# State-space steps taken in pairs: one product of 2048 columns in place of two of 1024

## The chip, the core and the metric

The kernel runs on one core of a Trainium2 chip. A core has five engines that run side by side and wait for one another through semaphores: TensorE (PE, matrix products), VectorE (DVE), ScalarE (ACT), GpSimd (POOL) and SyncE (SP, which here only issues DMAs). The metric is the device time of one execution in microseconds (us), lower is better.

## What is computed

The program is a network of two layers on an input of 4 images, 512 channels and 64 x 64 = 4096 positions. Only the state-space (mamba) part of layer 0 is touched by the change. Cut down to it:

```python
xn = layer_norm(group_norm(x))                     # LayerNorm 1, over the 512 channels
for chunk of 128 channels (4 of them):             # each a sequence of 4096 steps in time
    xc = silu(conv4(in_proj(chunk)) + conv_b)      # 256 inner channels
    dt_rows, B, C = x_proj(xc)                     # 16 values of B and 16 of C at each time
    dt = softplus(dt_proj(dt_rows) + b)
    for s in range(16):                            # 16 states of each inner channel
        h[s] = exp(dt * A[:, s]) * h[s](t - 1) + (dt * xc) * B[s]
        y += h[s] * C[s]
    ym = out_proj((y + D * xc) * silu(z)) + skip * chunk
x1 = x + proj(layer_norm(ym)) + proj_b             # LayerNorm 2, residual
```

The attention layer that follows (from about 8300 us on) is the same in both kernels.

## The kernel before

**Tiling.** The stage `mamba_stage` works on blocks of T = 512 time steps. One group (index `g`, 128 of them) is one chunk of 128 channels of one image over 512 time steps. The 256 inner channels and the 16 states are laid out so that one step `s` (0 to 15) holds 128 partitions x `NM` = 2 x 512 columns: partitions 0 to 63 have states 0 to 7 and partitions 64 to 127 have states 8 to 15, and `s % 2` chooses the half of the channels (`f`). So steps `2 kk` and `2 kk + 1` use the same two rows of B and the same two rows of C. The loop body is eight groups (`CH`), two images times four chunks. `c = ch % 4` is the chunk; work that belongs to the whole image block hangs on certain chunks.

**One step.** ACT makes the decay factors `dA[:, m]` = exp(dt A) for m = 0, 1 (`decay`, line 704) in PSUM. `dA` has a single buffer, so the decay of step n and half m waits until the scan of step n - 1 and half m is done. DVE multiplies u = dt xc by the row of B (`drive`, line 796, 1024 columns, B spread over the partitions by a matmul into the PSUM bank `bB`), and runs two scans of 512 columns, `tensor_tensor_scan` (line 814), which are the recurrence in time. For the steps in `POOL_STEPS` = (3, 6, 8, 15) the product with B is done by POOL instead (line 946). POOL multiplies the states by the row of C (`weigh`, line 956, 1024 columns), and PE adds the results into `yp` (`total`, line 564). There are `HR` = 4 buffers of `h` and of `hc`, so the scans of step n wait until `weigh` has done step n - 4.

**Order by hand.** Each engine has its own program, in which the work for the next group is placed at certain steps s of the present one: on ACT the convolution's SiLU at s = 3 (`inner`, 659), the copy of B and C rows at 5 (`rows`, 667), the exponential of dt at 8 (`exp_part`), its rounding term at 9 (`one_part`), the logarithm at 10 (`ln_part`, 691) and the gate's SiLU at 12 (`gate`, 697). SiLU and Ln each need a table of their own, and the table of Exp has to be loaded again before the next decay. On DVE the gated sum of the group before stands at s = 3 (`gated`, 826), its output at 6 (`out`, 831), `positive` (838) at 10, and the means and residuals of the two LayerNorms (`centre` 785, `post` 845) at 14 and 15. On POOL `rounded_off` (926) stands at 8, and `step_size` (dt, 932) and `step_input` (u, 937) behind the product of step 10. SP then copies dt and u twice into `dt2` and `u2` with four DMAs of 256 KB each (`twice`, line 408), because both partition halves need them. The next group's first decay waits for `dt2`, its first `drive` for `u2`.

In DVE's body `drive` of step s + 1 is issued ahead of the scans of step s:

```python
if s < NS - 1:
    if s + 1 not in POOL_STEPS:
        drive(n + 1, s + 1, ch, g)
elif after:
    drive(n + 1, 0, ch + 1, g + 1)
scans(n, s, ch, g, i % PAIRS * CH + ch)
```

Of the kernel before, what the change touches and what calls it, by code (L numbers as in the profile page):

```python
# [20 lines left out]
HR = 4  # L21
# [4 lines left out]
CSTEPS = 2 * CPAIRS  # L26
POOL_STEPS = (3, 6, 8, 15)
POOL_AT = (0, 4, 6, 13)
# [198 lines left out]
def mamba_stage(nc, io, k, x1, cd):  # L227

    x = io["x"]
# [8 lines left out]
    with ExitStack() as ctx:  # L240
# [12 lines left out]
        sq = [sb(f"sq{j}", [P, KT, T]) for j in range(2)]  # L253
# [11 lines left out]
        bq = sb("bq", [P, len(POOL_STEPS), T])  # L265
        hc = [sb(f"hc{j}", [P, NM, T]) for j in range(HR)]
# [17 lines left out]
        u_ready, dt_ld, u_ld = sem("u_ready"), sem("dt_ld"), sem("u_ld")  # L284
# [38 lines left out]
        def q_no(what, i, rel):  # L323
# [4 lines left out]
        SPREAD_PE = {2: 2, 4: 3, 5: 4, 7: 5, 9: 6, 11: 7, 13: 8, 15: 9}  # L328
# [3 lines left out]
        YG_DVE, OUT_DVE, REL_DVE, EP_DVE, EQ_DVE = 3, 6, 10, 14, 15  # L332
        LOST_POOL, DT_POOL, U_POOL, ROWS_POOL = 8, 10, 10, 11
        SCALED1_POOL, SCALED2_POOL, HALO_IN_POOL, HALO_OUT_POOL = 1, 4, 7, 12
        TOTAL = [[], [(1, NS - 2), (1, NS - 1)], [], [(0, 0), (0, 1)], [], [(0, 2), (0, 3)]] + [
            [(0, t - 2)] for t in range(6, NS)]
        ND = NS - len(POOL_STEPS)

        def by_dve(s):
            return sum(t not in POOL_STEPS for t in range(s))  # L340
# [24 lines left out]
        def _(sp):  # L365
# [8 lines left out]
            def load_xr(i, j):  # L374
                sp.wait_ge(x_st, 16 * (2 * i + j))
                sp.dma_start(xr[:, :, :], block_of(x, i, j)).then_inc(xr_ld, 16)
# [28 lines left out]
            def twice(to, src, done):
                for m in range(NM):
                    for half in range(2):
                        sp.dma_start(to[half * HALF:(half + 1) * HALF, :, m, :],
                                     src[m * HALF:(m + 1) * HALF, :, :]).then_inc(done, 16)

            def dt_twice(g, q):
                sp.wait_ge(dt_ready, g + 1)
                twice(dt2[q], dt, dt_ld)

            def u_twice(g, q):
                sp.wait_ge(u_ready, g + 1)
                twice(u2[q], u, u_ld)

            def body(i, first, last):
                for ch in range(CH):  # L420
# [4 lines left out]
                    if ch % KT == 0 and not first:  # L425
                        store(i - 1, j, i, ch - 1)
                        if j:
                            load_xr(i, 0)
                        else:
                            load_xr(i - 1, 1)  # L430
# [8 lines left out]
                    if after:  # L439
                        dt_twice(g + 1, 1 - q)  # L440
                        u_twice(g + 1, 1 - q)
                        c_load(g + 1, 1 - q, 0)
                        b_load(g + 1, 1 - q)

            load_xn(0, 0)
            sp.dma_start(xr[:, :, :], block_of(x, 0, 0)).then_inc(xr_ld, 16)
# [4 lines left out]
            b_load(0, 0)  # L451
            dt_twice(0, 0)
            u_twice(0, 0)
            bodies(sp, body)
            store(BODIES - 1, 0, BODIES - 1, CH - 1)
            load_xr(BODIES - 1, 1)
# [5 lines left out]
        def _(pe):  # L462
# [86 lines left out]
            def spread(g, kk, q):  # L549


                s = 2 * kk - 3
                need(pe, dbx_ready, ND * g + by_dve(s + 1) if kk > 1 else ND * (g - 1) + by_dve(s + NS + 1))
                mm(bB[kk % 2][:, :], k["sel"][:, kk, :], dbc[q][:, :], start=True, stop=True).then_inc(B_ready, 1)  # L554
# [6 lines left out]
            def total(g, s):  # L561
                need(pe, hc_ready, NS * g + s + 1)
                for m in range(NM):
                    ins = mm(yp[m * HALF:(m + 1) * HALF, s % 2, :], k["both"][:, :], hc[s % HR][:, m, :],  # L564
                             start=False, stop=(s >= NS - 2))
                ins.then_inc(hc_used, 1)

            def body(i, first, last):
                for ch, s, before, after in steps(first, last):
                    g = CH * i + ch  # L570
                    if after and s == CONV_PE:
                        for m in range(NM):
                            conv(i, ch + 1, m)
                    if after and s == XPROJ_PE:
# [3 lines left out]
                    for back, t in TOTAL[s]:  # L578
                        if before or not back:
                            total(g - back, t)  # L580
                    kk = SPREAD_PE.get(s, -1)
                    if 0 <= kk < NPAIR:
                        spread(g, kk, ch % 2)
                    elif kk >= NPAIR and after:
                        if kk == NPAIR:
                            pe.wait_ge(P_free, p_no("xproj", i, ch + 1) + 1)
                        spread(g + 1, kk - NPAIR, 1 - ch % 2)
# [19 lines left out]
            for kk in range(2):  # L607
                spread(0, kk, 0)
            gate(0, 0)
            bodies(pe, body)  # L610
            for s in range(2):
                total(NG - 1, NS - 2 + s)
# [1397 lines left out]
```

## Time and profile before

| | us |
|---|---|
| three runs: median (lowest to highest) | 11161.97 (11160.57 to 11168.61) |
| the profiled execution, its own time | 11163.01 |
| its span, first to last instruction | 11161.3 |
| DVE busy in the span | 9380.1 (84%) |
| PE busy | 9223.0 (83%) |
| POOL busy | 7987.1 (72%) |
| ACT busy | 6684.2 (60%) |

The profile is one execution. Its busy shares are averages over two stages: the state-space stage takes some 8300 us of the span, and the attention stage the rest, with other limits. A group of instructions is named by its line in the kernel, engine and operation, output and inputs. "Idle before" is the time that the engine stood still just ahead of the instruction, with the one that released it behind an arrow.

### The profile page before, as it was taken

How to read it: one execution, taken by the hardware profiler on the slowest of the kernel's cores; microseconds unless marked ns; L12 is line 12 of the kernel's file. 1: busy time of each engine (PE TensorE's matmuls, PEld its weight loads, DVE VectorE, ACT ScalarE, POOL GpSimd, SP SyncE). 2: the span in 40 equal slices, each digit the busy share in tenths (PEclk: the TensorE clock that was granted, in tenths of full speed). 3: DMA queues.
4: the chain of work that ended last, by engine and by line, in shares of the span. 5: the costliest groups of instructions: out<-in, count | busy, mean ns of one | idle time of the engine just before them, and what ended most of it. 6: DMA issues, size and time to landing. Idle time of an engine off the chain costs nothing. (4 is left out here: it accounts for less than half of the span.)

```text
span 11161.3 us, 125264 instructions
## 1 busy us (share of the span) xinstructions
PE 9223.0 (83%) x28836; PEld 3747.7 (34%) x28836; DVE 9380.1 (84%) x9102; ACT 6684.2 (60%) x10154; POOL 7987.1 (72%) x4118
## 2 busy tenths in 40 slices
PE   3788888888888888888888888888868999999997
PEld 1222222222222222222222222222225555555554
DVE  5999899998999889999999999998966777777775
ACT  3677667666677766767667776766743333333332
POOL 2888888888888888888888888888862333333332
PEclk9899999999999999999999999999989999999998
DMA  5343433434333343343434334343330011011010
GB/s 171 84 103 90 100 96 94 108 96 102 92 95 98 92 101 92 98 105 94 103 91 103 93 92 102 92 105 98 97 93 17 25 29 28 25 29 28 25 28 20
DMA packets 525406, 902.30 MB, mean 81 GB/s; under 512 B 65400, under 2 KB 203808, under 8 KB 522400
## 3 DMA queue, kind: packets, MB, share of 16 engines
q1 hardware_dynamic: 524576, 893.08, 31.6%
q8 instruction: 296, 4.85, 0.2%
q14 instruction: 534, 4.37, 0.1%
HBM read 545.76 MB, written 75.50 MB: 56 GB/s over the span
## 5 line engine op out<-in xcount | busy, mean ns | idle before, releaser
L956 POOL TENSOR_TENSOR hc<-h,cq 128x1024 f32<-128x1024 f32 x2048 | 4801.8, 2361 | 774.2 <-DVE h L814 620.3
L704 ACT ACTIVATE dA<-dt,A 128x512 f32<-128x512 f32 x4096 | 2782.1, 687 | 2327.1 <-DVE h L814 2286.2
L814 DVE TENSOR_TENSOR_SCAN h<-dA,state,dbx 128x512 f32<-128x512 f32 x3072 | 3731.7, 1266 | 275.6 <-ACT dA L704 272.8
L564 PE MATMUL yp<-hc,both 128*64 128x512 f32 x8192 | 2253.9, 646 | 972.9 <-POOL hc L956 972.1
L796 DVE TENSOR_TENSOR dbx<-u,bB 128x1024 f32<-128x1024 f32 x1536 | 1872.0, 1219 | 348.0 <-PE bB L554 210.1
L814 DVE TENSOR_TENSOR_SCAN h<-dA,state,dbp 128x512 f32<-128x512 f32 x1024 | 1255.5, 1268 | 91.4 <-POOL dbp L946 91.4
L946 POOL TENSOR_TENSOR dbp<-u,bq 128x1024 f32<-128x1024 f32 x512 | 1207.4, 2358 | 156.4 <-DVE h L814 98.2
L564 PEld LDWEIGHTS yp<-hc,both 128*64 128x64 f32 x8192 | 451.9, 139 | 2550.6 <-POOL hc L956 1673.1
L554 PE MATMUL bB<-dbc,sel 128*128 128x512 f32 x2048 | 1299.1, 720 | 3.4 <-DVE dbx L796 3.4
L1906 POOL TENSOR_TENSOR a_X<-a_X,a_qn 128x512 f32<-128x512 f32 x128 | 208.1, 1657 | 918.8 <-PE a_bc L1280 797.7
L1916 POOL TENSOR_TENSOR a_half<-a_l 128x256 f32<-128x256 f32 x256 | 188.4, 736 | 854.2 <-DVE a_l L1777 854.2
L468 PE MATMUL bP<-xc,w_xp 128*128 128x512 f32 x512 | 361.1, 844 | 475.3 <-ACT xc L660 475.3
L554 PEld LDWEIGHTS bB<-dbc,sel 128*128 128x128 f32 x2048 | 335.7, 206 | 925.1 <-issue 739.5
L704 ACT ACT_TABLE_LOAD x382 | 490.1, 1283 | 6.7
L468 PE MATMUL bP<-xn,w_tap 128*128 128x512 f32 x1024 | 468.0, 600 | 14.8 <-ACT xn L648 9.9
L1280 PE MATMUL a_pr<-a_up,a_wo 128*128 128x512 f32 x1024 | 472.8, 605 | 3.3 <-POOL a_up L1918 3.3
L1777 DVE TENSOR_TENSOR a_l<-a_wb,a_v 128x512 f32<-128x512 f32 x512 | 328.5, 682 | 159.5 <-PE a_wb L1384 144.2
L468 PE MATMUL bQ<-xn,w_tap 128*128 128x512 f32 x1024 | 460.5, 592 | 1.0 <-ACT sq L642 1.0
L710 ACT ACTIVATE state<-h 128x2 f32 (+1 forms) x2047 | 388.9, 190 | 0.0
L559 PE MATMUL yp<-xc,ddiag 128*128 128x512 f32 x512 | 318.1, 755 | 37.4 <-DVE yg L826 36.8
L1702 DVE TENSOR_TENSOR a_prd<-a_q,a_k 128x512 f32<-128x512 f32 x512 | 337.1, 719 | 2.6 <-PE a_bg L1344 2.5
L468 PEld LDWEIGHTS bP<-xc,w_xp 128*128 128x128 f32 x512 | 111.9, 242 | 666.5 <-ACT xc L659 501.3
(244 smaller groups left out, 14393.2 us busy)
## 6 DMA issues: line engine op xcount, KB each, us to landing
cq<-cd SPq DMA_DIRECT2D x1024, 256.0 KB, 4.0
bq<-cd SPq DMA_DIRECT2D x1024, 128.0 KB, 4.2
dt<-dt SPq DMA_DIRECT2D x512, 256.0 KB, 4.4
u<-u SPq DMA_DIRECT2D x512, 256.0 KB, 4.8
xs<-in_x_dram SPq DMA_DIRECT2D x16, 2048.0 KB, 7.8
xn<-in_x_dram SPq DMA_DIRECT2D x32, 1024.0 KB, 5.4
xr<-in_x_dram SPq DMA_DIRECT2D x32, 1024.0 KB, 5.3
x<-xr SPq DMA_DIRECT2D x32, 1024.0 KB, 5.7
```

What stands on the lines that cost most here:

```text
L468: ins = mm(bank[:, :], w, v, start=(a == 0), stop=(a == last))
L554: mm(bB[kk % 2][:, :], k["sel"][:, kk, :], dbc[q][:, :], start=True, stop=True).then_inc(B_ready, 1)
L564: ins = mm(yp[m * HALF:(m + 1) * HALF, s % 2, :], k["both"][:, :], hc[s % HR][:, m, :], start=False, stop=(s >= NS - 2))
L704: A(dA[:, m, :], dt2[q][:, s % 2, m, :], ACT.Exp, scale=k["A"][:, s % 2 * NM + m, s // 2:s // 2 + 1]).then_inc(dA_ready, 1)
L710: A(kept[:, s % 2, :, s // 2:s // 2 + 1], h[s % HR][:, :, T - 1:T], ACT.Copy).then_inc(st_saved, 1)
L796: tt(dbx[b][:, :, :], u2[ch % 2][:, s % 2, :, :], bB[s // 2 % 2][:, :].unsqueeze(1).broadcast_to([P, NM, T]), ALU.mult).then_inc(dbx_ready, 1)
L814: nc.vector.tensor_tensor_scan(h[s % HR][:, m, :], dA[:, m, :], src[:, m, :], start, ALU.mult, ALU.add).then_inc(scan_done, 1)
L946: tt(dbp[:, :, :], u2[q][:, s % 2, :, :], bq[:, a, :].unsqueeze(1).broadcast_to([P, NM, T]), ALU.mult).then_inc(dbp_ready, 1)
L956: tt(hc[s % HR][:, :, :], h[s % HR][:, :, :], cq[part % 2][:, kk % CPAIRS, :].unsqueeze(1).broadcast_to([P, NM, T]), ALU.mult).then_inc(hc ...
L1280: ins = mm(bank, wt, mv, start=(a == 0), stop=(a == last))
L1702: ins = tt(prd[:, x % 2, a, :].rearrange("p (s t) -> p s t", s=NB), q[:, c, n * W:(n + 1) * W].unsqueeze(1).broadcast_to([P, NB, W]), kx[: ...
L1777: tt(l2[:, n % 2, :], wb[n % 2][:, :], v[:, c, :], ALU.mult).then_inc(wb_free, 1)
```

## The change

Steps are taken in pairs (`kk` = 0 to 7, steps `2 kk` and `2 kk + 1`), with the same bytes in the buffers.

- The product with B (`drive`) is one DVE operation of 2048 columns for both steps. It is issued behind the scans of the first step of the pair before; that of pair 0 of the next group stands behind the scans of step 15. POOL makes the products of pairs 2 and 6, in chunk c = 2 of pair 6 alone (`POOL_PAIRS`), ahead of its products with C of pairs 0 and 3 (`POOL_AT`).
- The product with C (`weigh`) is one POOL operation of 2048 columns, which waits for all four scans of the pair. `h` and `hc` have two buffers of a pair each; the scans of pair kk wait until `weigh` has done pair kk - 2. ACT saves the last state once in a pair, PE totals a pair at a time (`TOTAL`), at step 2 kk + 3.
- `rounded_off` stands on POOL ahead of the product with C of pair 4. dt and u are made in halves of 512 columns in the order dt0, u0, dt1, u1, ahead of the product with C of pair 5, and copied by 16 DMAs of 128 KB instead of 8 of 256 KB.
- The squares of LayerNorm 2 go into `xr`, the buffer of the residual, which is therefore loaded at c = 2 instead of c = 0. `post` and `centre` of the Q bank stay at step 15, those of the P bank move from step 14 to 15. The load of x waits for the squares' matmul, and the squares wait for the store.
- ACT's positions (`XC_ACT` and the rest) stay where they are.

```diff
-POOL_STEPS = (3, 6, 8, 15)
-POOL_AT = (0, 4, 6, 13)
+POOL_PAIRS = ((2, 6), (2, 6), (6,), (2, 6))
+POOL_AT = ((0, 3), (0, 3), (3,), (0, 3))
...
-        sq = [sb(f"sq{j}", [P, KT, T]) for j in range(2)]
+        sq = [sb("sq0", [P, KT, T]), xr]
+        scale_of = [sq[0][:, a, :] for a in range(2)]
...
-        dbx = [sb(f"dbx{j}", [P, NM, T]) for j in range(2)]
-        dbp = sb("dbp", [P, NM, T])
-        h = [sb(f"h{j}", [P, NM, T]) for j in range(HR)]
+        dbx = [sb(f"dbx{j}", [P, 2, NM, T]) for j in range(2)]
+        dbp = sb("dbp", [P, 2, NM, T])
+        h = [sb(f"h{j}", [P, 2, NM, T]) for j in range(2)]
...
-        SPREAD_PE = {2: 2, 4: 3, 5: 4, 7: 5, 9: 6, 11: 7, 13: 8, 15: 9}
+        SPREAD_PE = {1: 2, 3: 3, 5: 4, 7: 5, 9: 6, 11: 7, 13: 8, 15: 9}
-        YG_DVE, OUT_DVE, REL_DVE, EP_DVE, EQ_DVE = 3, 6, 10, 14, 15
-        LOST_POOL, DT_POOL, U_POOL, ROWS_POOL = 8, 10, 10, 11
+        YG_DVE, OUT_DVE, REL_DVE, EP_DVE, EQ_DVE = 3, 6, 10, 15, 15
+        LOST_POOL, DT_POOL, ROWS_POOL = 4, 5, 5
+        SCALED1_POOL, SCALED2_POOL, HALO_IN_POOL, HALO_OUT_POOL = 0, 1, 3, 6
+        TOTAL = {1: (1, NPAIR - 1), **{2 * kk + 3: (0, kk) for kk in range(NPAIR - 1)}}
...
+            def twice(g, q, hf):
+                for to, src, ready, done in ((dt2, dt, dt_ready, dt_ld), (u2, u, u_ready, u_ld)):
+                    sp.wait_ge(ready, 2 * g + hf + 1)
+                    for m in range(NM):
+                        for half in range(2):
+                            sp.dma_start(to[q][half * HALF:(half + 1) * HALF, hf, m, :],
+                                         src[m * HALF:(m + 1) * HALF, hf, :]).then_inc(done[hf], 16)
...
-                    if s:
-                        save(n - 1, s - 1, i % PAIRS * CH + ch)
+                    if s and s % 2 == 0:
+                        save(n - 1, s // 2 - 1, i % PAIRS * CH + ch)
...
+            def drive(kk, i, rel, g):
+                if kk == 0:
+                    for hf in range(2):
+                        dve.wait_ge(u_ld[hf], 64 * (g + 1))
+                dve.wait_ge(B_ready, by_dve(i, rel, kk) + 1)
+                need(dve, scan_done, NM * (NS * g + 2 * kk - 2))
+                tt(dbx[turn(rel, kk)][:, :, :, :].rearrange("p f m t -> p (f m) t"),
+                   u2[rel % 2][:, :, :, :].rearrange("p f m t -> p (f m) t"),
+                   bB[turn(rel, kk)][:, :].unsqueeze(1).broadcast_to([P, 2 * NM, T]), ALU.mult).then_inc(dbx_ready, 1)
...
+                if f == 0:
+                    need(dve, st_saved, NPAIR * (CH * i + ch) + kk - 1)
+                    need(dve, hc_ready, NPAIR * (CH * i + ch) + kk - 1)
...
-                    if s < NS - 1:
-                        if s + 1 not in POOL_STEPS:
-                            drive(n + 1, s + 1, ch, g)
-                    elif after:
-                        drive(n + 1, 0, ch + 1, g + 1)
-                    scans(n, s, ch, g, i % PAIRS * CH + ch)
+                    scans(n, s, i, ch, i % PAIRS * CH + ch)
+                    if s % 2 == 0 and s < NS - 2 and s // 2 + 1 not in POOL_PAIRS[ch % KT]:
+                        drive(s // 2 + 1, i, ch, g)
+                    if s == NS - 1 and after:
+                        drive(0, i, ch + 1, g + 1)
...
+            def weigh(g, kk):
+                part = kk // CPAIRS
+                if kk % CPAIRS == 0:
+                    pool.wait_ge(c_ld[part % 2], 32 * (CPARTS // 2 * g + part // 2 + 1))
+                need(pool, hc_used, NPAIR * g + kk - 1)
+                pool.wait_ge(scan_done, NM * (NS * g + 2 * kk + 2))
+                tt(hc[kk % 2][:, :, :, :].rearrange("p f m t -> p (f m) t"), h[kk % 2][:, :, :, :].rearrange("p f m t -> p (f m) t"),
+                   cq[part % 2][:, kk % CPAIRS, :].unsqueeze(1).broadcast_to([P, 2 * NM, T]), ALU.mult).then_inc(hc_ready, 1)
...
+                    for kk in range(NPAIR):
+                        for a, at in enumerate(POOL_AT[c]):
+                            if kk == at:
+                                drive(g, i, ch, a)
+                        if after and kk == LOST_POOL:
+                            rounded_off(g + 1)
+                        if after and kk == DT_POOL:
+                            for hf in range(2):
+                                step_size(g + 1, i, ch + 1, hf)
+                                step_input(g + 1, 1 - ch % 2, hf)
+                        weigh(g, kk)
```

## Rows read from the trace of the kernel before

**Rows 1.** Busy time of each engine (and instructions) in the state-space stage, by windows
```profile
340.00:8284.00 7944.00, 6491.80 (x16534) 2091.28 (x16534) 7200.10 (x6222) 5521.76 (x8834) 7010.11 (x3016) 0.92 0.39 96
```
**Rows 2.** The gated sum, once a group: ns min/median/max, first and last start
```profile
L826 DVE TENSOR_TENSOR yg<-yp,zs x128: 1195/1198/1225, 281.6 to 8283.7; 128x1024 f32<-128x1024 f32 x128
```
**Rows 3.** DVE waits from 1400 to 7400 us: us in total, times, longest
```profile
DVE h L814 <- ACT dA L704: 211.4, 196, 2.1
DVE dbx L796 <- PE bB L554: 156.0, 115, 2.9
DVE h L814 <- POOL dbp L946: 69.6, 23, 3.1
DVE dbx L796 <- DMA u<-u: 43.7, 53, 2.4
```
**Rows 4.** DVE groups by form, 1400 to 7400 us: busy, mean ns, idle before
```profile
L796 DVE TENSOR_TENSOR dbx<-u,bB 128x1024 f32<-128x1024 f32 x1139 | 1388.2, 1219 | 246.6 <-PE bB L554 156.0 <-DMA u<-u 43.7 <-issue 23.2
...
L785 DVE TENSOR_TENSOR y<-y,bQ 128x2048 f32<-128x2048 f32 x24 | 54.2, 2260 | 0.0
```
**Rows 5.** POOL groups by form, 1400 to 7400 us, same columns
```profile
L956 POOL TENSOR_TENSOR hc<-h,cq 128x1024 f32<-128x1024 f32 x1520 | 3564.1, 2362 | 575.0 <-DVE h L814 455.4 <-PE yp L564 119.5
...
L898 POOL TENSOR_TENSOR y<-y,sq 128x2048 f32<-128x2048 f32 x23 | 104.6, 4546 | 0.0
L898 POOL TENSOR_TENSOR xn<-xn,sq 128x2048 f32<-128x2048 f32 x23 | 95.9, 4168 | 0.0
```
**Rows 6.** DVE in order of time, one group: start, us, instruction, idle before
```profile
4071.37 4.81 DVE L814 TENSOR_TENSOR_SCAN h<-dA,state,dbx 128x512 f32<-128x512 f32 x4 [0.48 <-ACT dA L704]
...
4089.11 1.22 DVE L796 TENSOR_TENSOR dbx<-u,bB 128x1024 f32<-128x1024 f32 x1
4090.25 2.45 DVE L814 TENSOR_TENSOR_SCAN h<-dA,state,dbx 128x512 f32<-128x512 f32 x2
4092.74 1.22 DVE L796 TENSOR_TENSOR dbx<-u,bB 128x1024 f32<-128x1024 f32 x1
```
**Rows 7.** ACT in order of time, same group: detours between decays
```profile
4066.67 1.28 ACT L659 ACT_TABLE_LOAD   x1
...
4070.54 1.30 ACT L704 ACTIVATE dA<-dt,A 128x512 f32<-128x512 f32 x2
...
4086.21 0.67 ACT L673 ACTIVATE u<-bP,dtb 128x512 f32<-128x512 f32 x1
...
4088.45 1.35 ACT L704 ACTIVATE dA<-dt,A 128x512 f32<-128x512 f32 x2
...
4089.84 1.04 ACT L683 ACTIVATE yg<-u 128x1024 f32<-128x1024 f32 x1
...
4091.87 0.67 ACT L704 ACTIVATE dA<-dt,A 128x512 f32<-128x512 f32 x1
...
4093.58 1.28 ACT L691 ACT_TABLE_LOAD   x1
...
4097.24 1.30 ACT L704 ACTIVATE dA<-dt,A 128x512 f32<-128x512 f32 x2
...
4103.36 1.28 ACT L697 ACT_TABLE_LOAD   x1 [1.38 <-PE bQ L468]
...
4107.05 1.30 ACT L704 ACTIVATE dA<-dt,A 128x512 f32<-128x512 f32 x2
```
**Rows 8.** PE in order of time, same group
```profile
4096.77 1.98 PE L564 MATMUL yp<-hc,both 128*64 128x512 f32 x4 [3.77 <-POOL hc L956]
...
4103.21 1.08 PE L564 MATMUL yp<-hc,both 128*64 128x512 f32 x4
```
**Rows 9.** Windows of the same stretch: busy times, then granted clock, DMA share, GB/s
```profile
4096.70:4098.70 2.00, 1.93 (x5) 0.33 (x5) 2.00 (x4) 1.96 (x4) 2.00 (x2) 0.50 0.00 0
```
**Rows 10.** SP's copies of dt and u: issue time ns min/median/max
```profile
L408 SPq DMA_DIRECT2D dt<-dt x380: 613/649/1432, 1442.5 to 7388.3; - x190
L408 SPq DMA_DIRECT2D u<-u x380: 609/1138/1573, 1445.9 to 7392.8; - x190
```

More of the change, by code:

```diff
@@ L20 @@
 HALO = TAPS - 1
-HR = 4
 HALF = P // 2
@@ L424, in body @@
                         c_load(g, q, 1)
-                    if ch % KT == 0 and not first:
+                    if ch == 0 and not first or ch == KT and not first:
                         store(i - 1, j, i, ch - 1)
[L427 to L430, printed above, removed]
+                    if ch % KT == 2 and has_ln2(first, ch):
+                        load_xr(i + j - 1, 1 - j, i, ch - 1)
                     c_load(g, q, 2)
@@ L547, in extra_Q, with spread @@
                 in_Q(q_no("e", i, ch), pairs)
[L549 to L554, printed above, removed]
+            def spread(i, rel, kk):
+                if kk in POOL_PAIRS[rel % KT]:
+                    return
+                need(pe, dbx_ready, by_dve(i, rel, kk) - 1)
+                mm(bB[turn(rel, kk)][:, :], k["sel"][:, kk, :], dbc[rel % 2][:, :], start=True, stop=True).then_inc(B_ready, 1)
             def skip_term(g, q):
@@ L559, in skip_term, with total @@
                     mm(yp[:, m, :], k["ddiag"][:, m, :], xc[q][:, m, :], start=True, stop=False)
[L561 to L565, printed above, removed]
+            def total(g, kk):
+                need(pe, hc_ready, NPAIR * g + kk + 1)
+                for f in range(2):
+                    for m in range(NM):
+                        ins = mm(yp[m * HALF:(m + 1) * HALF, f, :], k["both"][:, :], hc[kk % 2][:, f, m, :],
+                                 start=False, stop=(kk == NPAIR - 1))
                 ins.then_inc(hc_used, 1)
@@ L577, in body @@
                         skip_term(g, ch % 2)
[L578 to L584, printed above, removed]
+                    if s in TOTAL and (before or not TOTAL[s][0]):
+                        total(g - TOTAL[s][0], TOTAL[s][1])
+                    if kk >= NPAIR and after:
                         if kk == NPAIR:
                             pe.wait_ge(P_free, p_no("xproj", i, ch + 1) + 1)
-                        spread(g + 1, kk - NPAIR, 1 - ch % 2)
+                        spread(i, ch + 1, kk - NPAIR)
                     if before and s == OUT_PE:
@@ L607, in _ @@
             for kk in range(2):
-                spread(0, kk, 0)
+                spread(0, 0, kk)
             gate(0, 0)
             bodies(pe, body)
-            for s in range(2):
-                total(NG - 1, NS - 2 + s)
+            total(NG - 1, NPAIR - 1)
             LAST = BODIES - 1
```

227 lines of the change are left out of this document (102 added, 125 removed).

## The prediction, made before the changed kernel was run

> **What bounds the kernel now.** I read the windows first. In the state-space stage DVE is busy for 7200 of 7944 us (91%) and POOL for 7010 (88%) [rows 1]. The reader is to see two engines that are both nearly full and hand work to each other, so that order matters as much as quantity. The gated sum, once a group, gives the period: (8283.7 - 281.6) / 127 = 63.0 us a group [rows 2]. DVE's waits come next: over 95 groups 211.4 us for ACT's decays, 156.0 for the B rows from PE, 69.6 for POOL's products with B and 43.7 for the copies of u [rows 3]. That is 2.2 + 1.6 + 0.7 + 0.5 = 5.1 us a group, and 57.9 us are DVE's own work. What the change is worth is the work that it takes from DVE, less what those waits grow by.
>
> **DVE's work.** Two scans back to back take 2.36 us a step (four take 4.81, the last of them 1.27, so one begins 1.18 behind the other), and a step with a product takes 3.63 from product to product [rows 6]. So a product of 1024 columns costs 1.27, and there are 12 in a group: 15.2 us. A DVE operation of 2048 columns that also reads a PSUM bank spread over its blocks takes 2.26 [rows 4]; it overlaps the next by 0.08, as the small one does (1.22 long, next one 1.14 later). DVE has 6.25 of them in a group (6, 6, 7, 6): 6.25 x 2.18 = 13.6 us. The gain is 1.6 us a group, and the work is 56.3 us. If that were all, the kernel would gain 128 x 1.6 = 205 us.
>
> The Trainium skill (Perfetto Trace Analysis, Optimizing Scalar/DVE Operations) says that grouping into larger operations can improve throughput if the engine is saturated. The trace agrees as far as the work goes, 2.26 us against 2 x 1.219 [rows 4]; whether it holds for the time is the first rival.
>
> **ACT's detours lose their cover.** This is the main term. ACT may compute the decay of a step only while the scans of the step before run or have run, and any other work of ACT in between lets DVE wait, unless DVE has something else to do. Before, a product (1.14) stood ahead of the scans of 12 of 16 steps, that is on either side of a detour. Now it stands only behind the even steps, 2.18 long. Take a group of the changed kernel from 0, the end of step 15 of the group before; each decay must start 0.83 ahead of its scan (4070.54 to 4071.37 [rows 6, 7]), and a decay takes 0.7.
> - SiLU of the convolution, s = 3. Scans of step 2 end at 11.5 (two products, three steps); the second decay of step 3 ends at 12.3; table, two SiLUs and table back take 3.87 (4066.67 to 4070.54 [rows 7]), so the decay of step 4 starts at 16.2 and its scan at 17.0. DVE would be there at 15.0, behind step 3 (odd, no product) and the gated sum of 1.1 [rows 2]. Wait: 2.0. Before, products on both sides left 0.48 [rows 6].
> - The exponential at 8 (2.24) is covered by the product behind step 8, but the term at 9 (2.03 [rows 7]) follows at once. With T = 31.5, the end of step 7, its end is T + 6.5, the scan of step 10 starts at T + 7.3 instead of T + 6.8: 0.5.
> - Ln at 10 (3.66, 4093.58 to 4097.24 [rows 7]): decay of step 11 starts at T + 11.6, its scan at T + 12.5; behind step 10 only `positive` stands (1.3), so DVE is there at T + 10.9. Wait: 1.5. Pair 6 is POOL's, so no product covers it.
> - The gate's SiLU at 12 (3.69 [rows 7]) has product 7 behind it. By itself it leaves 1.0. But it waits for PE, next.
>
> **POOL's hand-off is coarser.** One operation of 2048 columns on POOL took 4.17 or 4.55, two of 1024 take 4.7 [rows 5]; I take 4.5, the row whose operands lie like these. Pair 2 is done at 24.0. Then POOL has pair 2's product with C (28.5), the product with B for pair 6 (33.0), pair 3 (37.5), `rounded_off` (waits for ACT's term, 38.0, and takes 2.4: 40.4), pair 4 (44.9), dt and u by halves (four of some 1.27, worked out from 2.36 and 4.55 as a fixed part and columns: 50.0), pair 5 (54.5). Scans of step 14 may not start before 54.7. Free of everything else DVE would be there at 49.4 + 2.0.
> - PE's total of pair 4 starts at 44.9, the gate's four matmuls stand behind it, and ACT wants them at 47.3. After an idle time of 3.77 PE took 1.98 for what else takes 1.08, at a granted clock of 0.50 (1.2 GHz) [rows 8, 9]. A pair's total is twice that: 2 to 4 us, the gate's products 2 to 3. So ACT waits 1.6 to 4.5; before it was 1.38 here [rows 7]. I take 2.6, since PE again stands idle ahead of it, and the whole wait of DVE at step 13 is 3.5 (2.5 to 5.4). Step 14 then starts at 57, past POOL's 54.7, so that the two don't add up.
>
> The Trainium skill (TensorE: Matmul & The Clock Gate, What's actually happening) has the array at half its clock after idle time until it has been busy again; the window of [rows 9] agrees with its 0.50. By the page alone the upper end of this term would be the common one, and the time that of the third case.
>
> **Work of single chunks.** The squares at c = 1, s = 2, the two rstd's at s = 15 and 0, and the scales at c = 0 are detours of the same kind; with covers counted as above they leave 1 us a group on average (0.5 to 1.5), part of it hidden in the wait of step 13.
>
> **What shrinks.** The B rows (1.6 now) come ahead of the x projection on PE, and two pairs early: I leave 0.5, at pair 1 of a group, whose row stands behind the total of pair 6 and the extras (0 to 1). POOL's products with B (0.7) go to 0: that for pair 2 is ready at 9.2 and used at 15. The copies: SP issues 16 DMAs of 128 KB instead of 8 of 256 KB. Those took 0.65 (dt) and 1.14 (u) each to issue [rows 10], 7.2 in all; half the size is at 0.65 or below the same bytes' time, 16 x 0.65 = 10.4. From dt0 (46.2) this ends at 56.6, and the last lands some 4 us behind, at 61; the first product of the next group comes at 61 to 63. I leave 0.3 (0 to 1.5). The C and B rows queue behind them on SP, and POOL wants them from 65 on: nothing. The order of SP loses a wait for the store of x; the squares in `xr` wait for a store issued a whole group (63 us) earlier, and the residual is loaded half a group before `post` at the least: nothing, and if the cover fails, some 5 us once in four groups. Fewer state saves give ACT back 1.5 us of free time: nothing. The first and last group cost a few us, in the range.
>
> **Sum.** 56.3 work + 2.0 + 0.5 + 1.5 + 3.5 (ACT, PE and POOL) + 1.0 (chunks) + 0.5 (B rows) + 0.3 (copies) = 65.6, less 0.1 that overlaps: 65.5 us a group. That is 2.5 above 63.0, and 128 x 2.5 = 320 us. The profiled execution took 11163.0, the median of the runs is 1 us below. Forecast: 11162 + 320 = 11480. Its own range, with low ends (64.0) and most of the high ones (66.9), is 11290 to 11660.
>
> **Rivals.**
> 1. Faster: the waits don't grow. ACT's detours fall into waits that exist anyhow, and the 1.6 us of work are gained in full: 61.4 us, 10957. If the waits for B rows and POOL's products (2.3) go as well, 59.1 and 10660; if POOL's chain sets step 14 at 54.7, the group is 62.1 and the time 11050. I take 10960 (10700 to 11130). For it speaks that the two fullest engines both lose work; against it that every detour of ACT was already seen to stop DVE with more cover than is left. It decides when DVE's waits stay below 6.7 us a group. It is the case of the first rule above.
> 2. No difference: the growth of the waits and the gain cancel, 62.8 to 63.2 us, 11140 to 11184. It needs the waits at 6.7 instead of 9.2.
> 3. Much slower: TensorE is at half clock whenever it gets pair 4 (DVE's wait at 13 is 5.4), the B row of pair 1 and the copies of u are late at their upper ends: 56.3 + 2 + 0.5 + 1.5 + 5.4 + 1.0 + 1 + 0.8 = 68.5, which is 11870 (11660 to 11900). For it: an idle time of 3.77 was enough, and here it would be longer. Against it: DVE's delay also gives PE and SP time.
> That the operation isn't one of 2048 columns, or costs more than two, has the POOL rows against it (4.17 and 4.55) and no share of its own.
>
> **Chances.** Forecast 0.54, much slower 0.12, no difference 0.08, faster 0.26. A measurement of this kernel can tell about 0.2% (22 us) from no change. So slower 0.66, same 0.08, faster 0.26. The range reaches down into the faster case to 10940 and up to 11720, and leaves some 0.2 out.
>
> **What would show it.** The product with B should be at 2.26 to 2.3 us x800, POOL's with C at 4.5 x1024. The period from the gated sum should be 65.5. DVE's wait for ACT should be some 8 us a group, longest at steps 4, 11 and 13, ACT's wait for PE ahead of line 697's table at 2 to 3 us, and the wait for B rows below 0.7. If waits for ACT stay at 2 to 3 us a group, the term of the detours is wrong; if DVE waits for POOL's product with C at step 14, the POOL chain is longer than I have it. A period below 61.5 would mean that I missed cover.

## The result and the profile after

The changed kernel takes 11485.6 us (median of 4 runs, 11484.1 to 11486.7), the kernel before 11165.3 us beside it. The ratio is 1.0287 (95% interval 1.0269 to 1.0305): slower by 2.9%, 320 us. The forecast was 11480.

The page of the changed kernel: busy times, and the costliest groups of the stage (line, engine, operation, count | busy us, mean ns | idle before, releaser).

```profile
span 11481.7 us, 116227 instructions
PE 9135.1 (80%) x28388; PEld 3748.2 (33%) x28388; DVE 9307.9 (81%) x8366; ACT 6569.9 (57%) x9130; POOL 7685.1 (67%) x3062
...
L976 POOL TENSOR_TENSOR hc<-h,cq 128x2048 f32<-128x2048 f32 x1024 | 4637.4, 4529 | 1497.0 <-DVE h L834 1494.9
L834 DVE TENSOR_TENSOR_SCAN h<-dA,state,dbx 128x512 f32<-128x512 f32 x3200 | 3871.3, 1264 | 471.6 <-ACT dA L717 433.6
...
L813 DVE TENSOR_TENSOR dbx<-u,bB 128x2048 f32<-128x2048 f32 x800 | 1810.4, 2263 | 50.1 <-PE bB L566 35.5
L834 DVE TENSOR_TENSOR_SCAN h<-dA,state,dbp 128x512 f32<-128x512 f32 x896 | 1098.2, 1267 | 643.6 <-ACT dA L717 643.5
...
dt<-dt SPq DMA_DIRECT2D x1024, 128.0 KB, 2.3
u<-u SPq DMA_DIRECT2D x1024, 128.0 KB, 2.3
```

All four compute engines are busy for less time than before, and the kernel is slower. The gated sum gives the period, as in [rows 2]:

```profile
L846 DVE TENSOR_TENSOR yg<-yp,zs x128: 1193/1199/1225, 287.6 to 8642.0; 128x1024 f32<-128x1024 f32 x128
```

(8642.0 - 287.6) / 127 = 65.8 us a group against 63.0. From the first gated sum to the last that is 352 us more. The 320 us of the whole run are less because the part behind the last gated sum, with the attention layer, takes 2839.7 us against 2877.6, although its code is the same. DVE's wait there for one of PE's products (`a_xf` for `a_bl`) fell from 95.4 to 55.2 us. Every run below of a kernel in pairs has 2837 to 2845 us there, the two kernels by steps 2878 and 2881. Why is not known, but 38 us of each comparison between a kernel in pairs and the kernel before come from there and not from the stage.

The waits from 1400 to 7400 us (91 groups), DVE's first, as in [rows 3]:

```profile
DVE h L834 <- ACT dA L717: 775.3, 407, 5.5
DVE h L834 <- issue: 29.8, 11, 3.6
DVE dbx L813 <- PE bB L566: 25.9, 44, 0.7
DVE xr L865 <- PE bQ L479: 16.5, 12, 1.4
DVE h L834 <- POOL hc L976: 2.5, 1, 2.5
```
```profile
ACT L710 <- PE bQ L479: 259.8, 91, 4.6
```

DVE's wait for ACT rose from 2.2 to 775.3 / 91 = 8.5 us a group, that for B rows fell from 1.6 to 0.3, and those for POOL's products and for copies of u are gone. In all the waits are 850.0 / 91 = 9.3, and 65.8 - 9.3 = 56.5 us are work. The 57.9 of the prediction isn't the number to set beside it, since it left out smaller waits, 51.8 us in the same window (23.2 of them ahead of `drive`, 28.3 for the extra products). With them the kernel before has 5.6 us of waits and 57.4 of work a group, so the pairs took some 1 us of work away. Where the waits stand is seen in DVE's order of time over one group of chunk 3 (start, us, instruction, idle before):

```profile
4101.67 7.15 DVE L834 TENSOR_TENSOR_SCAN h<-dA,state,dbx 128x512 f32<-128x512 f32 x6
4108.74 1.20 DVE L846 TENSOR_TENSOR yg<-yp,zs 128x1024 f32<-128x1024 f32 x1
4111.92 2.46 DVE L834 TENSOR_TENSOR_SCAN h<-dA,state,dbp 128x512 f32<-128x512 f32 x2 [1.98 <-ACT dA L717]
...
4133.56 2.46 DVE L834 TENSOR_TENSOR_SCAN h<-dA,state,dbx 128x512 f32<-128x512 f32 x2 [0.18 <-ACT dA L717]
...
4138.75 2.46 DVE L834 TENSOR_TENSOR_SCAN h<-dA,state,dbx 128x512 f32<-128x512 f32 x2 [1.44 <-ACT dA L717]
...
4149.63 2.46 DVE L834 TENSOR_TENSOR_SCAN h<-dA,state,dbp 128x512 f32<-128x512 f32 x2 [3.89 <-ACT dA L717]
```

These are the scans of steps 4, 10, 11 and 13, behind ACT's detours for the SiLU, the rounding term, Ln and the gate. PE's order of time in the group ahead (chunk 2) shows the way from POOL to the last one and on to the end of the group:

```profile
4075.21 3.68 PE L577 MATMUL yp<-hc,both 128*64 128x512 f32 x8 [3.30 <-POOL hc L976]
4078.83 2.08 PE L479 MATMUL bP<-xn,w_z 128*128 128x512 f32 x2
4080.70 1.26 PE L479 MATMUL bQ<-xn,w_z 128*128 128x512 f32 x2
4084.83 3.48 PE L577 MATMUL yp<-hc,both 128*64 128x512 f32 x8 [2.88 <-POOL hc L976]
4088.24 1.13 PE L566 MATMUL bB<-dbc,sel 128*128 128x512 f32 x2
4089.21 3.60 PE L479 MATMUL bP<-y,w_proj 128*128 128x512 f32 x8
4092.64 3.60 PE L479 MATMUL bQ<-y,w_proj 128*128 128x512 f32 x8
```

Pair 4's total waits for POOL and runs at a granted clock of 0.50 (1.2 GHz), after PE stood idle for 3.3 us:

```profile
4075.20:4078.80 3.60, 3.59 (x8) 0.77 (x8) 3.30 (x3) 3.00 (x6) 3.52 (x3) 0.50 0.32 72
```

The gate's products stand behind it. Pair 5's total waits for POOL again, and behind it stand the extra products, which end at 4096.2. DVE reads the last of them at 4096.5. That second path will matter below.

### The profile page after: what moved, and what is told of

It reads as the page before. It is cut to its first block and busy times, and to the rows that moved or that the text cites. A ratio compares the mean times of both kernels' runs of the same rounds, so it can differ in the third digit from the quotient of the medians.

```text
span 11481.7 us, 116227 instructions
## 1 busy us (share of the span) xinstructions
PE 9135.1 (80%) x28388; PEld 3748.2 (33%) x28388; DVE 9307.9 (81%) x8366; ACT 6569.9 (57%) x9130; POOL 7685.1 (67%) x3062
## 5 line engine op out<-in xcount | busy, mean ns | idle before, releaser
L976 POOL TENSOR_TENSOR hc<-h,cq 128x2048 f32<-128x2048 f32 x1024 | 4637.4, 4529 | 1497.0 <-DVE h L834 1494.9
L834 DVE TENSOR_TENSOR_SCAN h<-dA,state,dbx 128x512 f32<-128x512 f32 x3200 | 3871.3, 1264 | 471.6 <-ACT dA L717 433.6
L577 PE MATMUL yp<-hc,both 128*64 128x512 f32 x8192 | 2592.5, 766 | 1368.6 <-POOL hc L976 1368.6
L813 DVE TENSOR_TENSOR dbx<-u,bB 128x2048 f32<-128x2048 f32 x800 | 1810.4, 2263 | 50.1 <-PE bB L566 35.5
L834 DVE TENSOR_TENSOR_SCAN h<-dA,state,dbp 128x512 f32<-128x512 f32 x896 | 1098.2, 1267 | 643.6 <-ACT dA L717 643.5
L577 PEld LDWEIGHTS yp<-hc,both 128*64 128x64 f32 x8192 | 598.7, 164 | 3046.1 <-POOL hc L976 1760.0
L966 POOL TENSOR_TENSOR dbp<-u,bq 128x2048 f32<-128x2048 f32 x224 | 1015.5, 4533 | 10.0 <-DMA u<-u 9.4
L566 PE MATMUL bB<-dbc,sel 128*128 128x512 f32 x1600 | 946.6, 676 | 3.1 <-DVE dbx L813 3.1
L479 PE MATMUL bQ<-dbc,w_dt 128*128 128x512 f32 x256 | 143.9, 644 | 287.1 <-DVE y L851 286.9
L945 POOL TENSOR_TENSOR yg<-u,yg 128x1024 f32<-128x1024 f32 x128 | 301.0, 2352 | 90.4 <-ACT yg L697 90.2
```

Source lines behind the costliest of these rows:

```text
L479: ins = mm(bank[:, :], w, v, start=(a == 0), stop=(a == last))
L566: mm(bB[turn(rel, kk)][:, :], k["sel"][:, kk, :], dbc[rel % 2][:, :], start=True, stop=True).then_inc(B_ready, 1)
L577: ins = mm(yp[m * HALF:(m + 1) * HALF, f, :], k["both"][:, :], hc[kk % 2][:, f, m, :], start=False, stop=(kk == NPAIR - 1))
L813: tt(dbx[turn(rel, kk)][:, :, :, :].rearrange("p f m t -> p (f m) t"), u2[rel % 2][:, :, :, :].rearrange("p f m t -> p (f m) t"), bB[turn( ...
L834: nc.vector.tensor_tensor_scan(h[kk % 2][:, f, m, :], dA[:, m, :], src[:, f, m, :], start, ALU.mult, ALU.add).then_inc(scan_done, 1)
L966: tt(dbp[:, :, :, :].rearrange("p f m t -> p (f m) t"), u2[rel % 2][:, :, :, :].rearrange("p f m t -> p (f m) t"), bq[:, a, :].unsqueeze(1 ...
```

## Experiments

All are made from the changed kernel unless it is said otherwise, and each ratio is to the kernel before, run beside it.

### Is the wait for the gate's products worth its time?

```diff
-CONV_PE, XPROJ_PE, D_PE, OUT_PE, DT_PE, Z_PE, EP_PE, EQ_PE = 0, 3, 3, 4, 6, 11, 13, 14
+CONV_PE, XPROJ_PE, D_PE, OUT_PE, DT_PE, Z_PE, EP_PE, EQ_PE = 0, 3, 3, 4, 6, 10, 13, 14
```

> The changed kernel with PE's two products of the gate issued at s = 10, ahead of pair 4's total, instead of behind it. Theory (ACT waits for the gate's products because they queue behind a total that waits for POOL): ACT's wait ahead of line 710's table goes from 2.85 us a group to under 0.5, DVE's wait at step 13 from 3.9 to about 1, the time by some 2.85 x 128 = 365 us to 11120 (11100 to 11200). Rival (POOL's product with C of pair 5 takes the place of that wait at once): DVE then waits for POOL at step 14 and the time stays above 11400.

Measured: 11482.3 us, ratio 1.0279 (1.0262 to 1.0296), that is no gain that counts. The wait itself went, as the theory has it: step 13 in chunk 2 waits 0.87 instead of 4.07. It came back at step 15:

```profile
4083.18 2.46 DVE L834 TENSOR_TENSOR_SCAN h<-dA,state,dbp 128x512 f32<-128x512 f32 x2 [0.87 <-ACT dA L717]
...
4096.06 0.75 DVE L865 SCALAR_TENSOR_TENSOR xr<-bQ,pb,xr 128x512 f32<-128x512 f32 x1 [2.58 <-PE bQ L479]
```
```profile
4084.65 3.45 PE L577 MATMUL yp<-hc,both 128*64 128x512 f32 x8 [7.67 <-POOL hc L976]
```

PE stands idle for 7.67 us until POOL gives it pair 5, at 4084.65 against 4084.83 without the edit, and the extra products follow only then. Both the theory and the rival as I had put them fall: what takes the wait's place is not POOL's product at step 14 but PE's extras behind POOL's pair 5.

The same by the clock instead of the order: three repeats of the B row's matmul for pair 7 fill PE's idle stretch.

```diff
+                for _ in range(3 if kk == 7 else 0):
+                    mm(bB[turn(rel, kk)][:, :], k["sel"][:, kk, :], dbc[rel % 2][:, :], start=True, stop=True)
                 mm(bB[turn(rel, kk)][:, :], k["sel"][:, kk, :], dbc[rel % 2][:, :], start=True, stop=True).then_inc(B_ready, 1)
```

> The changed kernel with the B row of pair 7 spread four times instead of once (three repeats of the same matmul, same result), in the stretch in which PE stands idle ahead of pair 4's total. Theory (part of the wait is that TensorE is at 1.2 GHz after that idle time): total and gate products take 1.94 + some 2.1 us instead of 3.68 + 3.1, ACT's wait falls from 2.85 to about 0.5 us a group, the time to some 11180 (11130 to 11300). Rival (the clock has no part in it, only the order has): the total stays at 3.5 us or the products' ends don't move, and the time stays at 11480, or goes up by what the repeats take (3 us a group, 11860).

Measured: 11502.7 us, ratio 1.0300 (1.0282 to 1.0317). Pair 4's total took 2.53 us instead of 3.68, and ACT's wait for the gate's products fell from 259.8 to 114.0 us, so the clock is part of that wait:

```profile
4079.41 2.53 PE L579 MATMUL yp<-hc,both 128*64 128x512 f32 x8 [2.37 <-POOL hc L978]
```
```profile
ACT L712 <- PE bQ L479: 114.0, 91, 2.9
```
```profile
DVE xr L867 <- PE bQ L479: 118.1, 46, 2.7
```

But DVE's wait for the extra products rose from 16.5 to 118.1 us, as with the gate moved (121.0 there). The time stays 23 us above the rival's 11480, for another reason than the rival's.

### Is the hand-off in pairs the cause, or the cover?

POOL's product with C by steps again, the rest by pairs:

```diff
-                pool.wait_ge(scan_done, NM * (NS * g + 2 * kk + 2))
-                tt(hc[kk % 2][:, :, :, :].rearrange("p f m t -> p (f m) t"), h[kk % 2][:, :, :, :].rearrange("p f m t -> p (f m) t"),
-                   cq[part % 2][:, kk % CPAIRS, :].unsqueeze(1).broadcast_to([P, 2 * NM, T]), ALU.mult).then_inc(hc_ready, 1)
+                for f in range(2):
+                    pool.wait_ge(scan_done, NM * (NS * g + 2 * kk + f + 1))
+                    ins = tt(hc[kk % 2][:, f, :, :], h[kk % 2][:, f, :, :],
+                             cq[part % 2][:, kk % CPAIRS, :].unsqueeze(1).broadcast_to([P, NM, T]), ALU.mult)
+                ins.then_inc(hc_ready, 1)
```

> The changed kernel with POOL's product with C cut into two of 1024 columns, the first of which waits for the first step of the pair alone; all else by pairs. Theory (POOL's chain from pair 2 on runs through ACT's rounding term, for which rounded_off waits, so that a hand-off 2.1 us earlier is lost there): 11420 to 11500. Rival (the coarser hand-off itself, h given back 2.2 us later for each pair, costs the time): 2.1 us a group less, 11215 (11180 to 11280).

Measured: 11529.8 us, ratio 1.0322 (1.0305 to 1.0339), 44 us slower than the changed kernel and outside both ranges, on the theory's side. POOL stood at `rounded_off` for ACT's rounding term for 202.9 us in all instead of 48.9: the half pair won ahead of it is lost there. Earlier in the group it now also waited for PE's total before it could write `hc` again, for which the changed kernel has no wait in this window. Two operations also take 4.68 where one takes 4.53.

```profile
POOL hc L977 <- PE yp L577: 350.3, 121, 7.3
POOL yg L945 <- ACT yg L697: 202.9, 90, 3.0
```

That there is no gain speaks against POOL's wait for the whole pair of scans as the cause. The hand-off of `hc` to PE stays a pair long in this run, with two buffers where the kernel before has four, so that side of the coarser hand-off isn't tested; and the run doesn't speak for cover yet.

The product moved by one step, with no work added:

```diff
-                    if s % 2 == 0 and s < NS - 2 and s // 2 + 1 not in POOL_PAIRS[ch % KT]:
+                    if s % 2 == 1 and s < NS - 1 and s // 2 + 1 not in POOL_PAIRS[ch % KT]:
                         drive(s // 2 + 1, i, ch, g)
```

> The changed kernel with DVE's product of the next pair behind the odd step instead of the even one, right ahead of its own scans. No work is added. Theory (a product is worth its time a second time where it covers a detour of ACT): the product of pair 7 no longer covers the gate's SiLU at 12 and comes on top, 2.2 us a group; the exponential at 8 is bare too (1.6 us, most of it hidden behind the wait at step 13). Time 11760 (11700 to 11900). Rival (DVE's waits come from POOL and PE, not from missing cover): within 40 us of 11486.

Measured: 11748.6 us, ratio 1.0517 (1.0499 to 1.0534), 263 us or 2.1 us a group more, as the theory has it. In the trace step 13 follows a wait of 4.73, and the product of 2.26, which would have stood inside that wait, comes behind it. Added up over the window from DVE's order of time, the wait ahead of step 13 rose from 3.6 to 5.7 us a group, by about the product's length. A part of the loss is a new wait of 180.5 us (2.0 us a group) of the scans for their own product right ahead of them, a hand-off of 0.41 each (mean of 440, 0.25 to 0.76) that I had not counted:

```profile
4068.49 2.46 DVE L834 TENSOR_TENSOR_SCAN h<-dA,state,dbp 128x512 f32<-128x512 f32 x2 [4.73 <-ACT dA L717]
4070.86 2.26 DVE L813 TENSOR_TENSOR dbx<-u,bB 128x2048 f32<-128x2048 f32 x1
4073.53 4.81 DVE L834 TENSOR_TENSOR_SCAN h<-dA,state,dbx 128x512 f32<-128x512 f32 x4 [0.41 <-DVE dbx L813]
```

So the run doesn't give the price of cover alone: the two together made 2.1 us, and a part of each is hidden in other waits.

### The detour at step 3

First taken away: `ACT.Silu` replaced by `ACT.Identity` in `inner`, which leaves the SiLU of the convolution and its two table loads out of the computation.

```diff
-                A(xc[q][:, 0, :], bP[:, :], ACT.Silu, bias=k["cb"][:, 0:1]).then_inc(P_free, 1)
-                A(xc[q][:, 1, :], bQ[:, :], ACT.Silu, bias=k["cb"][:, 1:2]).then_inc(Q_free, 1)
+                A(xc[q][:, 0, :], bP[:, :], ACT.Identity, bias=k["cb"][:, 0:1]).then_inc(P_free, 1)
+                A(xc[q][:, 1, :], bQ[:, :], ACT.Identity, bias=k["cb"][:, 1:2]).then_inc(Q_free, 1)
```

> The changed kernel with the convolution's SiLU replaced by a plain copy with bias, which needs no table: two table loads of 1.28 us a group are left out of the computation and of ACT's detour at s = 3. Theory (the detour at 3 stands on the path that sets the group, since POOL's chain starts from pair 2): DVE's wait at step 4, 2.0 us in chunks 0, 1 (with the squares) and 3 and none in chunk 2, goes, and the whole chain moves ahead by 1.5 to 1.7 us a group: 11280 (11250 to 11330). Rival (as with the gate, what is gained here is given back at the end of the group, where DVE waits for PE's extra products): above 11440.

Measured: 11316.3 us, ratio 1.0135 (1.0119 to 1.0150), 169 us less, 1.3 us a group against the 1.5 to 1.7 expected. DVE's wait for ACT is 625.9 us over 93 groups, 6.7 a group and 1.8 less; waits for the extra products grew by some 0.6. So this wait, unlike the gate's, is on the path: POOL's chain starts behind it.

Then moved, with nothing left out:

```diff
-CONV_PE, XPROJ_PE, D_PE, OUT_PE, DT_PE, Z_PE, EP_PE, EQ_PE = 0, 3, 3, 4, 6, 11, 13, 14
-SPREAD_PE = {1: 2, 3: 3, 5: 4, 7: 5, 9: 6, 11: 7, 13: 8, 15: 9}
-XC_ACT, DBC_ACT, EXP_ACT, ONE_ACT, LN_ACT, Z_ACT = 3, 5, 8, 9, 10, 12
+CONV_PE, XPROJ_PE, D_PE, OUT_PE, DT_PE, Z_PE, EP_PE, EQ_PE = 0, 4, 3, 4, 6, 11, 13, 14
+SPREAD_PE = {1: 2, 2: 3, 3: 4, 7: 5, 9: 6, 11: 7, 13: 8, 15: 9}
+XC_ACT, DBC_ACT, EXP_ACT, ONE_ACT, LN_ACT, Z_ACT = 4, 5, 8, 9, 10, 12
```

> The changed kernel with nothing left out, but the convolution's SiLU at s = 4 on ACT, where a product of 2048 columns stands behind the step (PE's x projection follows at 4, the B rows of pairs 3 and 4 come at 2 and 3). Theory (cover): the same 1.5 to 1.7 us a group as without the tables, 11280 (11250 to 11340). Rival (a detour of 3.9 us costs the same wherever it stands, or is given back): above 11440.

Measured: 11507.4 us, ratio 1.0308 (1.0292 to 1.0324), no gain but 22 us more than the changed kernel. The wait at step 4 is gone, but ACT's copy of the B and C rows at step 5 now comes right behind the SiLU and waits for PE's x projection, and the wait of DVE moves to step 6:

```profile
ACT dbc L678 <- PE bP L479: 146.2, 79, 4.0
```
```profile
4122.42 0.60 ACT L678 ACTIVATE dbc<-bP 128x512 f32<-128x512 f32 x1 [1.06 <-PE bP L479]
```

The edit was incomplete, and says nothing against cover.

### Orders that suit the pairs

The gate at 10 and the extra products ahead of pair 5's total:

```diff
-CONV_PE, XPROJ_PE, D_PE, OUT_PE, DT_PE, Z_PE, EP_PE, EQ_PE = 0, 3, 3, 4, 6, 11, 13, 14
-SPREAD_PE = {1: 2, 3: 3, 5: 4, 7: 5, 9: 6, 11: 7, 13: 8, 15: 9}
+CONV_PE, XPROJ_PE, D_PE, OUT_PE, DT_PE, Z_PE, EP_PE, EQ_PE = 0, 3, 3, 4, 6, 10, 12, 12
+SPREAD_PE = {1: 2, 3: 3, 5: 4, 7: 5, 9: 6, 11: 7, 12: 8, 15: 9}
```

> The changed kernel with the gate's products at s = 10 and, besides, PE's extra products (LayerNorms and output projection) and the next group's first B row at s = 12, ahead of pair 5's total, which waits for POOL. Theory formed from the run with the gate alone (its 2.9 us came back as waits of DVE for the extra products, which stood behind pair 5's total): now the gain stays, 365 us, 11120 (11080 to 11200). Rival (POOL's chain itself holds DVE at the end of the group): 11480, with DVE waiting for POOL's product with C.

Measured: 11062.3 us, ratio 0.9908 (0.9893 to 0.9923). That is 423 us less than the changed kernel, 3.3 us a group, and less than the kernel before. It settles what held the gate's gain back: DVE has no wait for the extra products left. PE starts them while POOL is still at pair 5, and they no longer stand behind its total (this group is of chunk 0, and POOL is done with pair 5 at 4016.3). The extras weren't moved without the gate, so the run shows that the two together give the gain, and not that each is needed:

```profile
4017.56 3.60 PE L479 MATMUL bQ<-y,mean 128*128 128x512 f32 x8
4021.09 3.65 PE L577 MATMUL yp<-hc,both 128*64 128x512 f32 x16
```

Both moves together, the SiLU at 4 with the rows still at 5 (the edits of the two runs above):

> Both moves together: the convolution's SiLU at 4, the gate's products at 10, the extras and the first B row at 12; all work and all operations as in the changed kernel. Theory (the pairs save 1.6 us a group of DVE's work, which the order by hand of the kernel before had hidden behind 4 us of new waits): 65.8 - 2.9 - 1.6 = 61.3 us a group, 10920 (10870 to 11030), faster than the kernel before. Rival (the coarser hand-off costs in any order): not below 11160.

Measured: 11157.6 us, ratio 0.9993 (0.9984 to 1.0002), 95 us worse than the gate and extras alone: the copy's wait for the x projection costs more than the move gains (237.4 us in all). With the copy at 6:

```diff
-XC_ACT, DBC_ACT, EXP_ACT, ONE_ACT, LN_ACT, Z_ACT = 4, 5, 8, 9, 10, 12
+XC_ACT, DBC_ACT, EXP_ACT, ONE_ACT, LN_ACT, Z_ACT = 4, 6, 8, 9, 10, 12
```

> The changed kernel with gate and extras moved as in the run before, the convolution's SiLU at 4, and the copy of the B and C rows at 6 instead of 5. Theory formed from the two runs with the SiLU at 4 (ACT's copy of the rows at 5 came one step behind the SiLU and waited for PE's x projection, 1.6 to 2.5 us a group, which gave the gain back): with the copy at 6 the gain of 1.6 us a group stays, 11062 - 205 = 10860 (10820 to 10980). Rival (PE's or POOL's chain takes the place of the wait at step 4): 11040 or more.

Measured: 10921.8 us, ratio 0.9785 (0.9771 to 0.9798), 140 us less than with the SiLU at 3. The copy's wait is down to 14.6 us, and no wait is left at steps 4 to 6 but in chunk 2 (1.3 us at step 5, behind two affine operations); the gain is 1.1 us a group instead of 1.6, and DVE still has the waits for POOL's product with C at the end of some groups (25.8 us in all, 26.8 with the SiLU at 3). This pair of runs is the cleanest evidence for cover, since nothing was left out and the operations are the same; PE's x projection and two B rows moved with the SiLU.

The control: the move of gate and extras in the kernel before. It isn't quite the same move: in the changed kernel the next group's first B row went from 13 to 12 with the extras, here it stays at 13, behind them.

```diff
-CONV_PE, XPROJ_PE, D_PE, OUT_PE, DT_PE, Z_PE, EP_PE, EQ_PE = 0, 3, 3, 4, 6, 11, 13, 14
+CONV_PE, XPROJ_PE, D_PE, OUT_PE, DT_PE, Z_PE, EP_PE, EQ_PE = 0, 3, 3, 4, 6, 10, 12, 12
```

> The kernel before, steps one by one, with the same move of PE's work as in the run that became faster: gate's products at s = 10, extras at 12. Theory (the pairs themselves are worth 1.6 us a group of DVE's work once the order suits them): the kernel before gains less than the changed one, by its 0.9 us a group of ACT's wait for the gate's products at the most, 11050 to 11170, and stays at or above the changed kernel's 11062. Rival (all of the gain is the order, pairs are worth nothing): below 10950.

Measured: 11172.9 us, ratio 1.0005 (0.9996 to 1.0014), no difference. Its waits for decays are halved (211.4 to 109.1 us), but those for B rows and copies of u rise by more (156.0 to 261.8 and 43.7 to 104.1), while some smaller ones fall. 74.2 us of the waits for B rows are for that first row of the next group, where the kernel before has none:

```profile
4107.93 3.60 PE L468 MATMUL bQ<-sq,mean 128*128 128x512 f32 x8
4111.46 1.08 PE L564 MATMUL yp<-hc,both 128*64 128x512 f32 x4
4112.47 1.13 PE L554 MATMUL bB<-dbc,sel 128*128 128x512 f32 x2
4113.73 1.22 DVE L796 TENSOR_TENSOR dbx<-u,bB 128x1024 f32<-128x1024 f32 x1 [2.63 <-PE bB L554]
```

So the kernel before doesn't gain from this edit, but the edit leaves out a part of the move, and no other order of that kernel was tried. How much of the gain above needs the pairs isn't shown.

### The halves of dt and u, undone

```diff
...
-                            sp.dma_start(to[q][half * HALF:(half + 1) * HALF, hf, m, :],
-                                         src[m * HALF:(m + 1) * HALF, hf, :]).then_inc(done[hf], 16)
+                        sp.dma_start(to[q][half * HALF:(half + 1) * HALF, :, m, :],
+                                     src[m * HALF:(m + 1) * HALF, :, :]).then_inc(done[0], 16)
...
-                tt(dt[:, hf, :], dt[:, hf, :], lost[:, hf, :], ALU.add).then_inc(dt_ready, 1)
+                tt(dt[:, :, :], dt[:, :, :], lost[:, :, :], ALU.add).then_inc(dt_ready, 1)
...
-                tt(u[:, hf, :], dt[:, hf, :], xc[q][:, hf, :], ALU.mult).then_inc(u_ready, 1)
+                tt(u[:, :, :], dt[:, :, :], xc[q][:, :, :], ALU.mult).then_inc(u_ready, 1)
...
-                            for hf in range(2):
+                            for hf in range(1):
```

> The changed kernel with that part alone undone: dt and u made and copied whole (two POOL operations of 1024 columns, 8 DMAs of 256 KB). Theory (copies land ahead of their use either way, POOL's chain is 0.4 us shorter): 11420 to 11490. Rival (halves are what keeps the copies off the path): u is ready at the same time but its 256 KB copies need 1 us each to issue, DVE waits for them up to 1 us a group, 11500 to 11610.

Measured: 11449.0 us, ratio 1.0252 (1.0238 to 1.0266), 37 us less than with halves. This part of the change costs 0.3 us a group; four POOL operations of 1.27 in place of two of 2.36 ahead of pair 5 would be 0.4. No wait of DVE for copies appears in either run.

### The version that beats both

The order of the run at 10922, dt and u whole, and the affine operations of chunk 2 spread:

```diff
-AFFINE1_ACT, AFFINE2_ACT = (4, 4, 6, 6), (8, 10, 10, 11)
+AFFINE1_ACT, AFFINE2_ACT = (2, 3, 5, 6), (6, 6, 7, 8)
```

> All that the runs point to, with nothing left out: the order of the run at 10922 (SiLU at 4, rows at 6, gate at 10, extras at 12), dt and u whole, and the eight affine operations of chunk 2 spread over steps 2, 3, 5, 6 and 6, 6, 7, 8 instead of 4, 4, 6, 6 and 8, 10, 10, 11, where a single one fits between two steps without a wait. Theory (cover): chunk 2 loses its wait of 1.3 us at step 5 and half of that of 2.8 at step 11, 0.65 us a group on average, and whole dt and u give 0.3: 10800 (10770 to 10880). Rival (POOL's chain, for which DVE already waited 0.6 to 2.1 us at the end of some groups, takes it back): 10890 or more.

Measured: 10834.5 us, ratio 0.9707 (0.9694 to 0.9720): 2.9% faster than the kernel before and 5.7% faster than the changed one (10834.5 / 11485.6), with all of the computation. The gain is some 35 us smaller than the theory's; DVE now waits for copies of u, 25.7 us. The period is (7992.6 - 283.2) / 127 = 60.7 us, with 413.1 us of waits in the window or 4.2 a group. So its work is the changed kernel's 56.5, and its waits are 1.4 us a group below the 5.6 of the kernel before: the order gave more than the saved work, and 38 of the 331 us stand behind the stage.

```profile
DVE h L834 <- ACT dA L717: 346.3, 394, 2.8
DVE h L834 <- issue: 29.4, 60, 2.3
DVE dbx L813 <- DMA u<-u: 25.7, 21, 1.7
```

## Why the prediction was right, and where it was not

**DVE's work: right after the change, too large a gain.** The product of 2048 columns was forecast at 2.26 us x800 and took 2.263 x800; the work at 56.3 and came to 56.5. But the start, 57.9, held 0.5 us of waits that weren't counted, and the gain was some 1 us and not 1.6. Where the rest of it went, no run shows.

**The number was helped by luck.** The forecast of 11480 misses 11485.6 by 6 us, which is closer than the working. The period was 65.8 us and not 65.5, which is 38 us over 128 groups; the part behind the stage, at which the forecast changed nothing, gave 38 us back.

**ACT's detours: right in place and size.** Forecast waits of 2.0 (step 4), 0.5 (10), 1.5 (11), 3.5 (13); in chunk 3 they were 1.98, 0.18, 1.44 and 3.89, and DVE's wait for ACT was 8.5 us a group where "some 8" stood. Averaged over all chunks they were 1.4, 0.3, 2.1 and 3.6. The trace shows that each wait stands behind a detour; that missing cover is the reason is shown for the SiLU, whose wait vanished when it moved to an even step with its table loads kept, and for the gate's SiLU by the wait that grew when its product was moved away. For the rounding term and Ln it is argued. Chunk 2 has no wait at step 4: DVE makes its product of pair 2, and that covers. I had added that product to the work and not taken it as cover. The scales and affine operations at 10 and 11 made 2.84 and 2.77 of the 1.44 in chunks 0 and 2, within the "1 us a group".

**POOL's chain and ACT's wait for PE: right in size, the reading of it was wrong.** ACT's wait was 2.85 us against 2.6, and pair 4's total took 3.68 at half clock, in the range of 2 to 4. But the prediction has the next bound at POOL's 54.7 us, 2.3 us earlier than step 14, so that this wait was priced at its full length. It is worth nothing by itself: two runs took it away, the one by order in full and the other by clock for the greater part, and changed nothing for the better. A second path of the same length runs from POOL's pair 5 over PE's total to the extra products, which DVE reads at step 15. The step that failed is "Step 14 then starts at 57, past POOL's 54.7, so that the two don't add up": the bounds behind step 14 were not followed to the end of the group. This term of the sum came out right because both paths are about equally long in this kernel; with both shortened the time fell by 423 us.

**What shrinks.** The B rows went to 0.3 (0.5 forecast). The copies were costed too high: the halves issue at a median of 0.6 us as worked out, but land 2.3 us later, not 4, and nobody waits for them. POOL's side of the halves is the cost of that part, 37 us. The squares in `xr` left no wait of DVE for a load or store from 1400 to 7400 us; this part was not run alone.

**The rivals.** "Faster: the waits don't grow" was a rival with 0.26. It did not come in this order. With the order moved, the kernel in pairs is at 11062, 10922 and 10834 us, below the kernel before; how much of that is the pairs' is open, as the control shows. The rule of larger operations (the Trainium skill, Perfetto Trace Analysis, Optimizing Scalar/DVE Operations) names its condition, a saturated engine. DVE was busy for 91% of the stage, and still what decided was where the larger operation stands. The much slower case did not come: TensorE was at half clock for pair 4 in the group shown, but the gate's second product was already back at 1.26 us.

## What to carry to other kernels

In a kernel whose engines have their order written out by hand, an operation on the busiest engine also covers another engine's detours. Before two are fused into one, list each detour with what stands behind it before and after: here some 1 us a group of saved work and 2.6 us less of other waits were outweighed by 6.3 us more of one wait. When a long wait is found, follow what the waiting engine needs up to the end of the period before pricing it, since a second path of the same length makes its removal worth nothing; and move the positions of all engines together, since the best of these versions has the slower kernel's products of 2048 columns in another order. Give the old version the same freedom before the difference is put down to the new operation: here that was done for one move only, and not in full. And compare the parts that the change doesn't touch, which here moved by 38 us.

## What the runs showed of the hardware

- A copy of 128 KB between SBUF tiles landed 2.3 us after its issue, one of 256 KB 4.4 to 4.8 us; the small ones took 0.6 us each to issue, the large ones of u 1.14 at the median in the kernel before. At these medians the issue of all of them is 9.6 us a group for the sixteen small ones and 7.2 for the eight large ones, an estimate, and DVE waited for neither when run in the changed kernel's order.
- A scan that reads the product issued right ahead of it on the same engine begins 0.41 us later on average (0.25 to 0.76; `dbx`, 440 times in the run with the product behind odd steps).
- On GpSimd an operation of 2048 columns took 4.53 us where two of 1024 took 4.68, only 3% less; the same operation in place on `xn`, whose rows are 515 long, took 4.17.
